# Expert tiles in reversed order, and a record buffer of its own for the last batch

**Trace summary.** The page is one execution under the profiler, slowest core; times in us unless marked ns, Lnnn a source line. Parts: engine busy times, 40 slices in busy tenths (PEclk is TensorE's granted clock), DMA queues, the critical chain, the costliest instruction groups (busy, mean ns, idle before and its releaser), DMA issues. The chain is left out here.

```text
span 956.3 us, 27002 instructions
## 1 busy us (share of the span) xinstructions
PE 864.4 (90%) x8022; PEld 659.4 (69%) x8023; DVE 661.6 (69%) x1751; ACT 592.9 (62%) x1655; POOL 634.0 (66%) x622
## 2 busy tenths in 40 slices
PE   6899998999999999999999998349999999999991
PEld 6678877778778778878878776326665666666660
DVE  4678899898998898899899999624443434434430
ACT  4478877878877877878878876224444444444440
POOL 2646667677768768767867765525667666667652
PEclk9899999999999999999999999769999999999996
DMA  7203222222221231231221221127778777887982
GB/s 233 67 22 84 64 72 57 63 51 74 62 67 59 63 90 33 67 88 32 76 79 32 70 74 26 39 53 121 127 123 128 120 127 122 121 131 127 121 118 34
DMA packets 169467, 79.28 MB, mean 83 GB/s; under 512 B 129674, under 2 KB 162146, under 8 KB 169410
## 3 DMA queue, kind: packets, MB, share of 16 engines
q1 hardware_dynamic: 153730, 59.87, 27.3%
q0 software_dynamic: 15680, 18.69, 13.1%
HBM read 36.57 MB, written 18.29 MB: 57 GB/s over the span
## 5 line engine op out<-in xcount | busy, mean ns | idle before, releaser
L629 ACT ACTIVATE e<-bank,nmx 128x77 f32<-128x77 f32 x512 | 123.6, 326 | 87.0 <-DVE nmx L785 86.4
L1165 POOL DMA_INDIRECT out_dram<-wql,pair x71 | 112.7, 1587 | 68.8 <-issue 52.4
L1127 POOL TENSOR_TENSOR ql<-qp,qh 128x512 bf16<-128x512 f32 x64 | 78.9, 1233 | 70.8 <-ACT qh L666 69.9
L1115 POOL TENSOR_TENSOR qt<-qs,cst 128x512 f32<-128x512 f32 x64 | 83.1, 1298 | 52.9 <-ACT qs L704 41.2
L791 DVE TENSOR_TENSOR pTl<-bank,pTh 77x512 bf16<-77x512 f32 x128 | 86.9, 679 | 24.8 <-ACT pTh L621 24.5
L1153 POOL DMA_INDIRECT wkh<-xn_rows,pair x71 | 72.8, 1025 | 36.1 <-issue 19.8
L621 ACT ACTIVATE pTh<-bank 77x512 f16<-77x512 f32 x128 | 76.1, 594 | 18.3 <-PE bank L443 16.4
L443 PE MATMUL bank<-cst,e 128*77 128x128 f32 x512 | 77.8, 275 | 2.0 <-ACT e L629 2.0
L390 PE MATMUL bank<-kbd,qh 128*128 128x308 f16 x256 | 76.0, 297 | 2.2 <-DMA kbd<-kst 2.2
L390 PE MATMUL bank<-woh,oTh 128*128 128x256 f16 x256 | 69.7, 272 | 8.2 <-DVE xres L833 7.9
L1145 POOL DMA_INDIRECT pair_list<-rec,adr x64 | 65.7, 1026 | 16.0 <-issue 11.3
(11 more groups left out here) (219 smaller groups left out, 3067.1 us busy)
## 6 DMA issues: line engine op xcount, KB each, us to landing
stage<-in_L_ffn_w_kernel_dram SPq DMA_DIRECT2D x32, 256.0 KB
kbd<-kst SPq DMA_DIRECT2D x128, 38.5 KB
xin<-in_x_dram SPq DMA_DIRECT2D x16, 256.0 KB
stage<-in_L_ffn_wo_kernel_dram SPq DMA_DIRECT2D x16, 256.0 KB
xres<-in_x_dram SPq DMA_DIRECT2D x16, 256.0 KB
out_dram<-xres SPq DMA_DIRECT2D x16, 256.0 KB, 2.2
xn_rows<-xn SPq DMA_DIRECT2D x16, 256.0 KB, 2.2
cin<-in_ctx_dram SPq DMA_DIRECT2D x16, 77.0 KB
```

The costliest lines, as they stand in the source:

```text
L629: last = nc.scalar.activation(e[:, j % 2, cols], bS[j % 2][:, cols], ACT.Exp, bias=nmx[:, j % 2, h:h + 1])
L1115: Q.tensor_tensor(qt2[:, :, :], qs[:, ::-1, :], sines, ALU.mult).then_inc(s["qt2_done"], 1)
L1127: Q.tensor_tensor(ql[:, g, :, :], qp[:, :, :], qh[:, g, :, :], ALU.subtract).then_inc(s["q_ready"], 1)
L1165: Q.indirect_dma_start(out, bass.IndirectOffsetOnAxis(pair[:, kk, 0:1], 0), yw[:, kk % 4, :], None, compute_op=ALU.add).then_inc(s[f"scatt ...
```

**Starting point.**

| | before |
|---|---|
| time, median of 3 runs | 959.97 us (958.65 to 963.37) |
| the profiled execution: own time | 958.22 us |
| the profiled execution: span | 956.3 us |
| TensorE (PE) busy | 864.4 us, 90% |
| VectorE (DVE) busy | 661.6 us, 69% |
| ScalarE (ACT) busy | 592.9 us, 62% |
| GpSimd (POOL) busy | 634.0 us, 66% |
| record stores (L1145) | 64, 1026 ns each on POOL |
| gathers (L1153) | 71, 1025 ns each on POOL |
| scatters (L1165) | 71, 1587 ns each on POOL |

**Reference program.**

```python
x = x + tanh(g_xattn[0]) * xattn(layernorm(x), ctx, ctx, lens, ...)
x = x + tanh(g_ffn[0]) * ffn(layernorm(x), gate, w0, w1, wo)

def ffn(x, gate, w0, w1, wo):            # 8 experts, top 2
    gate_logits = einsum('ble,en->bln', x, gate)
    top_w, top_i = top_k(gate_logits, 2)
    probs = softmax(top_w)
    weights = zeros_like(gate_logits).at[b, l, top_i].set(probs)
    h = silu(einsum('ble,neh->blnh', x, w0)) * einsum('ble,neh->blnh', x, w1)
    return einsum('blne,bln->ble', einsum('blnh,nhe->blne', h, wo), weights)
```

**Change tried.** The tables are written from the last tile to the first, so that the tiles of no expert come first and expert 0 comes last, and the table of waits follows that order. The buffers of the records (`rec`) and their addresses (`adr`) get a second copy, which only the last batch uses; VectorE no longer waits for the stores of the batch before, ahead of writing it. The waits ahead of the second stage stay as they were.

```diff
-        adr = sb("adr", [P, T * TOPK], i32)
+        adr2 = sb("adr", [P, 2, T * TOPK], i32)
...
-        tok, rec = sb("tok", [P, T * TOPK], f32), sb("rec", [P, T * TOPK, 2], i32)
+        tok, rec2 = sb("tok", [P, T * TOPK], f32), sb("rec", [P, 2, T * TOPK, 2], i32)
...
         def route_places(dve, b):
             V, c = nc.vector, b - 2
+            which = int(isinstance(c, int) and c == B - 1)
+            rec, adr = rec2[:, which], adr2[:, which]
...
-            wait(dve, "list_out", c * 16 * T * TOPK)
+            if not which:
+                wait(dve, "list_out", c * 16 * T * TOPK)
...
-            link(V.tensor_scalar(tabe[:, :], etf[:, :], float(NE - 1), float(KC), ALU.min, ALU.mult))
-            link(V.tensor_tensor(tabc[:, :], clf[:, :], jcol, ALU.add))
+            link(V.tensor_scalar(tabe[:, :], etf[:, ::-1], float(NE - 1), float(KC), ALU.min, ALU.mult))
+            link(V.tensor_tensor(tabc[:, :], clf[:, ::-1], cst[:, C_J:C_J + TILES][:, ::-1], ALU.add))
             new, old = slice(1, TILES), slice(0, TILES - 1)
-            link(V.tensor_tensor(firstf[:, new], etf[0:1, new], etf[0:1, old], ALU.subtract))
-            link(V.tensor_tensor(firstf[:, new], firstf[:, new], cmpb[0:1, old, NE - 1], ALU.add))
+            etr, padr = etf[0:1, :][:, ::-1], cmpb[0:1, :, NE - 1][:, ::-1]
+            link(V.tensor_tensor(firstf[:, new], etr[:, old], etr[:, new], ALU.subtract))
+            link(V.tensor_tensor(firstf[:, new], firstf[:, new], padr[:, new], ALU.add))
...
-                store_records(rows)
-
-        def store_records(which):
-
+                store_records(rows, b - 2 if j == 7 else b - 3)
+
+        def store_records(which, c):
+
+            last = int(isinstance(c, int) and c == B - 1)
+            rec, adr = rec2[:, last], adr2[:, last]
             for i in which:
```

**After the run.** Change in run time: -0.92%.

| | before | after |
|---|---|---|
| time, median | 959.97 us (958.65 to 963.37, 5 runs) | 952.07 us (951.25 to 952.28, 5 runs) |
| profiled execution: own time | 958.22 us | 951.34 us |
| profiled execution: span | 956.3 us | 949.4 us |
| scatters, ns each on POOL | 1587 | 1605 |

The ratio after to before, taken over the means, is 0.9908, with a 95% interval of 0.9885 to 0.9931: 0.9% faster. The medians differ by 7.9 us, the two profiled executions by 6.9 us.

The account below looks back on a forecast made before the run. The prediction took TensorE to bound the middle and the last four scatters' waits the end. From 959.97 us, with 8.3 us gone at the end, it expected 951.5 us, 8 times in 10 within 949.0 to 955.0 us.

Parts of the forecast that it names:

- At the end TensorE is not the limit; four scatters queue for the same rows: Tail: results ready at 938.48 us, last scatter issued at 947.84 us; each of the last four awaits the preceding landing.
- Scatters can follow each other 2.6 us apart, which ends the queue 8.3 us sooner: Tail: without those waits, three scatters after tile 67's scaling at 931.7 us put the last at 939.5, not 947.84 us.
- Nothing changes in when the results are ready: Tail: old scaling times kept, tile 67 scaled by 931.7 us and all results ready at 938.48 us.
- The start loses nothing, as tiles 1 to 4 wait for the scatter before in any case: Start of the expert tiles, around 640 us: tiles of no expert become tiles 0 to 3, at no cost.
- the rival, a stall of the start by the same waits: Start: pad scatters delay gathers; four stalls of 2.5 us each cancel the gain, about 962 us; no separate chance given.
- The middle keeps its time: Between start and end of the expert tiles: TensorE sets the pace, its work only changes order, so no time changes.
- The own record buffer saves nothing, as VectorE did not wait for stores: Last batch's records: VectorE's first write shows no idle time before it, so a second buffer gains nothing.

**Why the prediction was right, and where it was not.**

The main cause is the wait of each of the last four scatters for the one before it. A scatter is the indirect DMA from GpSimd that adds one tile's 128 rows to the output, and tiles of no expert are padding, of weight zero. Before, the four tiles of no expert (67 to 70) stood last, all added to the same pad rows, and so went out one by one, each 0.9 us after the one before it had landed: the last scatter started 9.36 us after the last result was ready. After, the last tiles belong to one expert and have tokens of their own, the scatters overlap, and the last one starts 0.28 us after its result. With the whole change kept and only these four waits put back, the kernel took 960.54 us, where the reversal alone took 953.17 us and the kernel before 961.98 us on the same chip. The forecast of 951.5 us within 949.0 to 955.0 us met 952.07 us. The mechanism and the size of the step were right; that the time itself came within 0.6 us is in part luck. The two profiled executions differ by 6.9 us where the medians differ by 7.9 us, and the one after entered its tail 1.32 us late, by what looks like a difference between executions.

- *At the end TensorE is not the limit; four scatters queue for the same rows.* This held. The four waits for a landing, 9.8 us in sum over the last 31 us, are gone.
- *Scatters can follow each other 2.6 us apart, which ends the queue 8.3 us sooner.* This held. The last four go out at 933.29, 936.00, 938.38 and 940.75 us, 2.4 to 2.7 us apart, and without the lag of 1.32 us that stood before the tail the last one came 8.41 us sooner. The 2.6 us was read from two scatters of which the second had waited a little for its result; GpSimd by itself needs 2.4 us, and the one distance of 2.7 us is probably a wait for the scatter two before to land, which the code always asks for.
- *Nothing changes in when the results are ready.* This step failed by 0.7 us. The forecast kept the old times of the last scalings, 931.22 us for tile 67 and 938.01 us for tile 70, 6.79 us apart; after, they are 932.54 and 940.00 us, 7.46 us apart. The DMA transpose of the last tile's input was issued at 932.97 us before and at 934.29 us after, 1.32 us later like the tiles ahead of it, but from there to TensorE's first matmul on it took 3.52 us before and 4.12 us after. It cost nothing here: GpSimd could not have issued the last scatter before 940.75 us in any case. In the three kernels whose last scatters overlap, this transpose took 4.1 us up to its matmul, and in the three with spaced scatters 3.5 to 3.6 us. For tile 69 it is the other way round, 3.3 to 4.2 us with overlapping scatters and 5.5 to 5.6 us with spaced ones. So it cannot be said that closer scatters slow a transpose; what sets these times stays open.
- *The start loses nothing, as tiles 1 to 4 wait for the scatter before in any case.* This held: the results of the first five tiles are 4.12 us apart before and after, and the rival, a stall of the start by the same waits, did not come.
- *The middle keeps its time.* This held for the cause, not to the microsecond. From tile 4 to tile 66 the profiled execution after won 1.4 us, with the reversal alone another lost 0.4 us, and with the record buffer alone, the tiles in their old order, one lost 0.5 us; we take these for differences between executions.
- *The own record buffer saves nothing, as VectorE did not wait for stores.* The time bears this out: the buffer alone gave 0.999 of the time before (0.9972 to 1.0007). The reason was too broad, being read from one execution. In two other kernels with one buffer VectorE did wait for a record store, 0.20 and 0.26 us, and its first write came about 0.3 us later; in the three profiles with the second buffer it showed no wait. So it can save some 0.3 us, too little to be seen in these times.

By the median a scatter lands 3.9 us after its issue, and 1.58 us of that is its own time on GpSimd. The Trainium skill, "DMA: Bandwidth & Descriptors", section "Anatomy of one DMA — SWDGE (gpsimd) path", gives a fixed 2.0 us and the bytes over 436 GB/s for one DMA issued from GpSimd, most of the fixed part a receipt that the last byte has been written. By this page of the Trainium skill, as an estimate, 128 rows of 1 KB need 2.3 us. That is 1.6 us short of the trace; the two meet if the time on GpSimd comes on top, which is our reading and was not tried. Such a latency hides behind other work, but not where each transfer waits for the one before it and nothing else is left to do.

**What to carry to other kernels.**

Look at the distance from the last result to the last store: it is the part of the tail that no faster arithmetic touches. Work that has to go one after another, such as padding that all writes to the same rows, belongs where something else sets the pace; at the start of this pipeline four such tiles cost nothing that shows, at its end they cost 8 to 9 us. And a wait that one trace does not show may still be there in the next execution: if it depends on a transfer's landing, look at more than one.

**What the runs showed of the hardware.**

Dependent scatters (128 rows of 1 KB, adding in DRAM) follow each other 4.7 to 5.2 us apart: about 4 us until the landing, and 0.94 us from there, through a tiny GpSimd operation that stands behind the wait, to the next issue. Scatters that do not wait for the one before go out 2.4 us apart at the closest when nothing else is on GpSimd: in the tail of the changed kernel 1.02 us until that operation starts, 0.60 us for it, and 0.75 us until the next scatter. The kernel holds each until the one two before it has landed, so no more than two were in flight at once.

TensorE's clock can fall in the tail. With the tiles of no expert first and the experts in old order, TensorE was idle for 3.23 us ahead of the last tile, its granted clock over a stretch of 3.7 us around the matmuls that followed was 0.57, and these started 0.21 us apart in place of 0.11 us, the lower of the two levels (1.2 and 2.4 GHz); that is about 1.2 us over the twelve matmuls. In the changed kernel, after 2.97 us idle, the matmuls stayed 0.11 us apart up to the last. The idle time just ahead does not decide it: with the four waits put back TensorE was idle for 2.13 us ahead of tile 69 and for 0.40 us ahead of tile 70, whose matmuls ran 0.21 us apart; with the record buffer alone it was idle for 2.08 and 0.49 us in the same places, and they stayed 0.11 us apart.
